# The copy of x to x1 begun by ScalarE's queue in the first block

### What does this kernel compute?

```python
h = jnp.maximum(_layernorm(x, axis=-1), 0.0)
x = x + segment_sum(edge_weight[:, None] * h[src], dst, num_segments=50000)   # this is x1
h = jnp.maximum(_layernorm(x, axis=-1), 0.0)
x = x + gnn_layer(h, edge_index, ...)          # two attention convolutions
```

### What does the change do?

The six transfers of the copy leave `edge_columns`, where SyncE issued them, and are issued by ScalarE in the first block, beside the four parameter loads that SyncE issues there. The semaphore that they raise, and the wait of the first scatter for it, stay as they were.

```diff
-def edge_columns(nc, k, src, dst, weight, next_dst, x, x1):
+def edge_columns(nc, k, src, dst, weight, next_dst):
...
             for to, frm in loads:
                 sp.dma_start(to, frm, allow_slow_non_contiguous=True).then_inc(loaded, 16)
-            whole = lambda table: table[0:N, :].rearrange("(a b e) d -> a b (e d)", a=80, e=5)
-            for i in range(0, N // 400, 25):
-                    sp.dma_start(whole(x1)[:, i:i + 25, :], whole(x)[:, i:i + 25, :]).then_inc(k["x1_copied"], 16)
-
-            sp.dma_start(x1[N:N + 2 * P, :], x[0:2 * P, :]).then_inc(k["x1_copied"], 16)
...
                 sp.dma_start(k["b1"][:], b1.rearrange("(c p) -> p c", p=P),
                              allow_slow_non_contiguous=True).then_inc(k["ready"], 16)
                 sp.wait_ge(k["ready"], 64)
+
+            @block.scalar
+            def _(act):
+                whole = lambda table: table[0:N, :].rearrange("(a b e) d -> a b (e d)", a=80, e=5)
+                for i in range(0, N // 400, 25):
+                    act.dma_start(whole(x1)[:, i:i + 25, :], whole(x)[:, i:i + 25, :]).then_inc(k["x1_copied"], 16)
+                act.dma_start(x1[N:N + 2 * P, :], x[0:2 * P, :]).then_inc(k["x1_copied"], 16)
...
-        edge_columns(nc, k, *ordered, ordered[1][1:E], x, x1)
+        edge_columns(nc, k, *ordered, ordered[1][1:E])
```

### What does the profiler show before the change?

One profiled execution on the slowest core, in us unless ns is written; L12 is line 12 of the kernel. 1 busy time (PEld: TensorE's weight loads), 2 busy tenths in 40 slices (PEclk: granted clock), 3 DMA queues, 4 the chain that ended last, 5 costly groups with the idle time before them and its releaser, 6 DMA issues. The chain is left out here.

```text
span 8301.0 us, 157219 instructions
## 1 busy us (share of the span) xinstructions
PE 5780.2 (70%) x28644; PEld 4600.7 (55%) x28644; DVE 6535.8 (79%) x31995; ACT 4121.6 (50%) x11975; POOL 4746.9 (57%) x4030
## 2 busy tenths in 40 slices
PE   1444444699999777777777699999977777777000
PEld 0333333699999544444444399999964444444000
DVE  1455444588888899999999799999977777777899
ACT  0222222466666455555555499999943333333233
POOL 1788888344444677777777511211157777777333
PEclk8556555799999666566666699999965555555555
DMA  8444444688888434444444487777722222233999
GB/s 272 78 79 79 79 79 79 202 300 305 304 299 306 138 117 127 134 138 138 144 145 146 148 289 277 280 271 279 280 82 74 79 83 86 88 89 90 320 345 327
DMA packets 606263, 1488.74 MB, mean 179 GB/s; under 512 B 74041, under 2 KB 229243, under 8 KB 596748
## 3 DMA queue, kind: packets, MB, share of 16 engines
q1 hardware_dynamic: 369532, 932.74, 32.5%
q0 software_dynamic: 226944, 501.80, 23.6%
q10 hardware_dynamic: 9456, 51.20, 1.5%
HBM read 831.40 MB, written 776.65 MB: 194 GB/s over the span
## 5 line engine op out<-in xcount | busy, mean ns | idle before, releaser
L1052 POOL DMA_INDIRECT ed_gl<-xl,ed_idx x788 | 1029.6, 1307 | 399.0 <-issue 224.5
L1236 PE MATMUL ed_acc<-ed_v,ed_same 128*128 128x512 f32 (+1 forms) x1576 | 1212.5, 871 | 0.0
L1488 PE MATMUL np_op<-np_w_part,np_hTa 128*128 128x258 f32 x6256 | 1043.6, 289 | 0.5 <-DVE np_hTb L1390 0.5
L1220 PE MATMUL ed_eb<-kept_ident,ed_e 128*128 128x128 f32 x1970 | 566.6, 403 | 673.5 <-DVE ed_e L1121 647.2
L1055 POOL DMA_INDIRECT ed_gr<-xr,ed_idx x788 | 847.8, 1076 | 240.1 <-issue 149.6
L1063 POOL DMA_INDIRECT agg<-ed_out,ed_last x788 | 819.4, 1040 | 260.5 <-issue 136.4
L966 POOL TENSOR_TENSOR np_g<-np_lr 128x516 f32<-128x516 f32 x391 | 508.1, 1300 | 718.9 <-DVE np_own L904 681.8
L1464 POOL TENSOR_TENSOR np_g<-np_lr 128x257 f32<-128x257 f32 x391 | 260.5, 666 | 1086.7 <-DVE np_own L1406 1036.0
L1488 PEld LDWEIGHTS np_op<-np_w_part,np_hTa 128*128 128x128 f32 x6256 | 860.8, 190 | 0.9 <-DVE np_hTb L1390 0.9
L1090 ACT ACTIVATE ed_p<-ed_dif 128x4 f32<-128x4 f32 (+1 forms) x788 | 160.8, 204 | 1401.1 <-DVE ed_dif L1195 1401.1
L992 PE MATMUL np_lp<-np_w_part,np_hTa 128*128 128x344 f32 x3128 | 777.9, 332 | 0.0
(11 more groups left out here) (173 smaller groups left out, 17525.9 us busy)
## 6 DMA issues: line engine op xcount, KB each, us to landing
agg<-np_neutral SPq DMA_DIRECT2D x65, 1560.0 KB
np_agg<-agg SPq DMA_DIRECT2D x65, 1560.0 KB
xl<-np_lr SPq DMA_DIRECT2D x65, 1548.0 KB
xr<-np_lr SPq DMA_DIRECT2D x65, 1548.0 KB
np_l<-xl SPq DMA_DIRECT2D x65, 1536.0 KB
agg<-np_neutral SPq DMA_DIRECT2D x65, 774.0 KB, 14.2
out_agg<-agg SPq DMA_DIRECT2D x65, 774.0 KB
xl<-np_lr SPq DMA_DIRECT2D x65, 771.0 KB, 3.5
```

Source lines behind the costliest of these rows:

```text
L1052: pool.indirect_dma_start(gl[t.slot][:], None, xl, bass.IndirectOffsetOnAxis(idx[t.slot][:, 0:1], 0), bounds_check=k["n"] - 1).then_inc(gl ...
L1220: ins = nc.tensor.transpose(eb[t.slot % 2][:, h, :], e[t.slot][:, h:h + 1].to_broadcast([P, P]), k["ident"][:])
L1236: nc.tensor.matmul(acc[q][:, 0:F], same[t.slot][:], v[q][:], start=True, stop=True).then_inc(s["acc_ready"], 1)
L1488: ins = nc.tensor.matmul(op[q][:, i, 0:G + 2], h[:, c * P:(c + 1) * P], w_parts[part][:, c, i, :], start=(n == 0), stop=(n == 3 * KC - 1))
```

### How fast was the old version?

| what | value |
|---|---|
| median of 3 runs | 8303.6 us (8296.18 to 8310.69) |
| the profiled execution's span | 8301.0 us |
| VectorE, TensorE, GpSimd, ScalarE busy over the span | 79%, 70%, 57%, 50% |
| the four parameter loads (L1617 to L1620) | issued at 3.60 to 4.99 us, landed 3.0 to 3.8 us after issue |
| gathers issued ahead of the first scatter (L719) | 16, the first of each pair at 57.95, 60.85, 63.48, 66.12, 83.76, 104.06, 121.20, 139.82 us |
| DMA between 50 and 200 us | engines 96% to 104% busy, 298 to 341 GB/s |
| DMA between 250 and 1000 us | engines 46% to 49% busy, 78 or 79 GB/s |

### What was predicted before the run?

Preparation, stalled until the copy ends near 160 us, was to bound the first scatter: gather at 209, plus 22 makes 231, 24 later than 207; 8303.6 + 24 = 8328 us. Predicted 8326 us, 8298 to 8342.

### Did it help?

New time over old: 1.0031, so close to no change.

The changed kernel takes 8332.56 us (median of 8 executions, 8329.24 to 8342.2); the kernel before, timed beside it, 8307.51 us. The ratio is 1.0031, with a 95% interval of 1.0021 to 1.0041: slower by 25 us.

The account below looks back on a forecast made before the run.

Parts of the forecast that it names:

- Only the first scatter counts, and it moves the end one to one: GpSimd, first scatter into x1 at 207.10 us: the stage then runs at GpSimd's pace, so whatever moves it moves the end.
- A small packet waits for one packet of the copy, 2.7 us: DMA engines shared by copy and small loads: each small packet waits for one copy packet, 2.7 us.
- The parameter loads need 60 turns, 162 us, and the block stands still until the copy is through: First block: 960 load packets, 60 an engine at 2.7 us, take 162 us; SyncE waits for them before the block ends.
- The copy takes 168 us less 7.4% for the gathers, 156 us, and ends near 160: Copy begun at about 4 us: 168 us with 7.4% for gathers, about 156 us alone, ending near 160.
- From there the preparation runs as before, 48.75 us to the first gather: Edge loads after the copy: 48.75 us to the first gather, as before, which puts that gather at 209 us.
- Eight pairs of gathers ahead of the scatter, 22 us: Between first gather and first scatter: eight pairs at 2.75 us, 22 us, putting the scatter at 231 us.
- The other side: Two hardware queues share engines by bytes: small loads lose some microseconds, copy's end stays the limit, about 8272 us; faster 0.16.

### Why was the prediction right?

The forecast was 8326 us, slower, and the kernel took 8332.56, against 8307.51 before. The forecast was worked out from a median of 8303.6 us, so it stood for 22 us more, and 25 were measured; the steps themselves add up to 8328 us, 24 more, and no step accounts for the 2 us between.

The main cause of the loss: the copy of 51.2 MB, begun beside the first small loads, makes each small packet of the preparation wait for one of its 64,000 B packets, 2.85 us a time. The preparation is what has to be done before the gathers: four parameter loads in the first block, the test of the edge lists, the edge columns. Between 9 and 157 us the queue of the copy had 819 packets and that of the small loads 813. The first block, whose loads are 60 packets on each DMA engine, lasted until 157 us instead of 9; the first scatter (GpSimd's first indirect addition into x1, which also has to wait for the copy) started at 232.27 us instead of 207.10, and the next stage at 1548.73 instead of 1524.07. These 25 us are the measured loss.

Step by step:

- *Only the first scatter counts, and it moves the end one to one.* Right. It moved by 25.2 us, the next stage by 24.7, the median by 25.05. Other kernels agree to 2 or 3 us: with the copy issued as late as before, on ScalarE's queue, the scatter came 2.7 us later than before and the time rose by 1.2; with the copy begun early in short runs, in three portions, the scatter came 15.6 us sooner and the time fell by 13.2.
- *A small packet waits for one packet of the copy, 2.7 us.* Right in kind and nearly in size: 2.85 us with runs of 64,000 B. The 2.7 was an average over 760 packets, and 43.73 MB are only about 683 packets of 64,000 B; with the small ones left out, the same sum gives 3.0. With the same bytes copied in runs of 25,600 and 5120 B it was 1.24 and 0.31 us, and the slowest parameter load landed 68.7 and 21.2 us after its issue instead of 151.7.
- *The parameter loads need 60 turns, 162 us, and the block stands still until the copy is through.* The last load landed at 156.9 us, close, but partly by luck. By 9 us 147 of the 960 small packets had gone through, beside 19 of the copy, and only the other 813, 51 on each engine, waited, until 157 us, 2.9 us each; 60 turns at 2.85 us would have been 171 us. Nor was it the end of the copy that ended the block: the turns were over 11 us before the copy landed.
- *The copy takes 168 us less 7.4% for the gathers, 156 us, and ends near 160.* This term missed. It took 164.3 us and ended at 167.9. Taking the gathers' share of the engines off was wrong: without gathers beside it the copy took 164.3 us instead of 167.2. Why it gained so little is not shown.
- *From there the preparation runs as before, 48.75 us to the first gather.* This missed by 5 us. It took 53.6 (157.27 to 210.89), since the loads of the edge lists met the last 11 us of the copy: from the first of them issued to their first use 17.8 us, not 13.0. So the two misses were of opposite sign: resumed 3 us earlier than forecast, then 5 us slower. The gather came at 210.89, forecast 209; that these two misses nearly cancelled was luck.
- *Eight pairs of gathers ahead of the scatter, 22 us.* It was 21.4.
- *The other side: if the two queues shared the engines by bytes, the small loads would lose little, and the time would be 8272 us.* They did not: between 9 and 20 us the two queues had 60 packets each, of 3.84 MB and 0.06 MB.

What the prediction didn't have is how little any one load matters. With the slowest parameter load (b1, 2 KB in 512 scattered elements) issued later, in the stage of the scatter, the first block ended at 65 us and the kernel still took 8332.55 us: the wait for the edge lists became 110 us. With runs of 25,600 B it was the same: the first block ended at 85 us, the lists were tested at 175.86, and the kernel took 8330.78 us. In both, the stage that came next waited until the copy was through (landed at 171.6 and 172.5 us). With runs of 25,600 B its loads took longer than an even spread over the engines would explain, 90 us against an estimate of 44 (563 packets over 16 engines at 1.24 us); how they are spread is not shown.

That the early start as such is worth something was shown by taking the hold away. With runs of 5120 B, and the copy issued in three portions so that ScalarE reached its barriers in time, the kernel took 8293.19 us, 0.9983 of the kernel before (0.9973 to 0.9992). Its copy landed at 174.5 us and its first scatter came at 191.54, so the preparation was still the limit. The same short runs with the copy in its old place gave 8304.08 us, 0.9996 (0.9986 to 1.0006). With the short runs issued in one go, it took 8333.45 us: ScalarE's issues lasted until 148 us and held up the first barrier as long as the packets had done. That 64,000 B runs in three portions might do as well was not tried.

### What carries over to other kernels?

A large transfer isn't free because it is begun early on an idle queue: ask which small loads will run beside it, count their packets on the DMA engine that has most of them, and multiply by the time of one packet of the large transfer. Do so for every stage up to the one that needs the transfer, not for the first alone: here the first stage was made 72 or 91 us shorter in two kernels, and nothing was gained. If the chain of small loads ends behind the transfer, load the small things first, as the kernel before did, or cut the large transfer into short runs, which gained 13 us here. Then look at how long the issuing engine is held by its issues, since it is missing from the next barrier for that long.

### What did the runs show of the hardware that had not been expected?

- The issue of a transfer can hold its engine while earlier transfers of the same engine are still under way. Issuing the copy's six transfers took ScalarE 4.6 us with 800 runs (64,000 B each), 81 us with 2000 runs (until 84.59 us) and 144 us with 10,000 (until 147.75 us). With 2000 runs the five large transfers were issued in 10.4 us, and the sixth, of 256 KB, took the other 70.6. In the old place SyncE was held in the same way with 10,000 runs, from 38.24 until 174.97 us.
- Small loads were held too: with b1 issued later, a load of 1.6 KB took SyncE 59.28 us to issue, from 107.44 us, while its other loads of the edge lists were waiting beside the copy.
- Runs of 5120 B copied from DRAM to DRAM about as fast as runs of 64,000 B: in the old place, 163.3 us (38.24 to 201.6) and 167.2 us (38.88 to 206.1), the second with eight pairs of gathers issued in its course, the first with gathers only from 177 us on.
